# Local attention stream of a two-layer block: side jobs of a step moved to other units, and square and root jobs of ScalarE moved behind the unit's exponential

**Trace summary.** How to read it: one execution, slowest core, us unless ns; L and a number is a source line. 1 busy time by engine, 2 the same in 40 slices (tenths; PEclk the granted TensorE clock), 3 DMA queues, 4 the chain that set the end, 5 groups by cost and what they waited for, 6 DMA issues and landing times.

```text
span 2380.7 us, 38426 instructions; the slowest of 8 cores (2366.1 to 2380.7 us)
## 1 busy us (share of the span) xinstructions
PE 2121.9 (89%) x12720; PEld 1003.4 (42%) x12720; DVE 1192.3 (50%) x1690; ACT 947.8 (40%) x1625; POOL 764.9 (32%) x601
## 2 busy tenths in 40 slices
PE   4999999999996778879999999967878799999998
PEld 2443223233233455554444444434555444444443
DVE  3414777777766777874221112147778742211236
ACT  2413776666753565553210111045555532101121
POOL 1000134445555455542510310124444325103111
PEclk9999999999997999989999999979889899999999
DMA  9604301110124300013860345200000139503449
GB/s 214 175 1 101 68 1 36 36 36 36 37 68 127 100 13 15 12 40 67 139 105 1 59 75 101 47 25 15 12 14 14 40 65 146 98 1 62 80 139 308
DMA packets 53403, 162.32 MB, mean 68 GB/s; under 512 B 6016, under 2 KB 6784, under 8 KB 52704
## 3 DMA queue, kind: packets, MB, share of 16 engines
q0 software_dynamic: 30560, 90.19, 21.4%
q1 hardware_dynamic: 20352, 61.29, 7.9%
q10 hardware_dynamic: 2304, 8.39, 0.9%
HBM read 199.70 MB, written 25.17 MB: 94 GB/s over the span
## 4 chain that ended last, share of the span: by engine, by line
PE 75%; DVE 10%; issue 7%; DMA 5%; ACT 3%; DVEq 0%; POOL 0%; ACTq 0%; SPq 0%; POOLq 0%
PE psum L1615 25%; PE psum L1635 10%; PE psum L572 9%; PE psum L903 6%; PE psum L559 5%; PE psum L464 5%; PE psum L962 3%; PE psum L361 2%; PE psum L579 2%; PE psum L1047 2%; PE psum L1005 2%; DVE wst L629 2%; DMA sf<-scr_s 2%; DVE nm L1118 1%; DMA w<-wv_a 1%
## 5 line engine op out<-in xcount | busy, mean ns | idle before, releaser
L1615 PE MATMUL psum<-h2T,w1b 128*128 128x512 bf16 x2752 | 596.6, 379 | 3.7 <-DVE z L1754 3.1
L1615 PEld LDWEIGHTS psum<-h2T,w1b 128*128 128x128 bf16 x2752 | 268.5, 98 | 327.0 <-issue 5.6
L629 DVE TENSOR_SCALAR wst<-psum 128x1024 bf16<-128x1024 f32 x256 | 310.9, 1223 | 96.2 <-PE psum L559 96.1
L1687 ACT ACTIVATE gel<-psum,b1g 128x512 f32<-128x512 f32 (+1 forms) x176 | 111.3, 683 | 608.9 <-PE psum L1615 608.8
L692 ACT ACTIVATE wst<-psum 128x1024 bf16<-128x1024 f32 x256 | 258.2, 1021 | 142.9 <-PE psum L559 142.9
L1237 ACT ACTIVATE attn<-psum,nm 128x640 bf16<-128x640 f32 (+4 forms) x256 | 185.9, 726 | 247.3 <-DVE nm L1118 244.0
L572 PE MATMUL psum<-wst,va 128*128 128x512 bf16 x1024 | 269.0, 382 | 12.0 <-DVE us L636 8.5
L1741 DVE SCALAR_TENSOR_TENSOR h4a<-psum,b1a,gel 128x512 bf16<-128x512 f32 x136 | 96.0, 747 | 362.2 <-ACT gel L1687 361.8
L1635 PE MATMUL psum<-w2b,h4a 128*128 128x512 bf16 x1088 | 240.3, 380 | 0.0
L1005 PE MATMUL psum<-kz,qr 128*128 128x128 bf16 (+1 forms) x752 | 161.2, 263 | 78.6 <-DVE atT L1111 78.1
L1491 POOL DMA_DIRECT2D w1b<-w_f x88 | 48.5, 552 | 535.3 <-PE psum L1615 530.6
(11 more groups left out here) (119 smaller groups left out, 2722.2 us busy)
## 6 DMA issues: line engine op xcount, KB each, us to landing
w1b<-w_f POOLq DMA_DIRECT2D x84, 512.0 KB, 5.4
w2b<-w_f POOLq DMA_DIRECT2D x22, 512.0 KB, 9.3
xr<-x SPq DMA_DIRECT2D x16, 512.0 KB, 6.9
scr_xn<-xr ACTq DMA_DIRECT2D x16, 512.0 KB, 5.4
yx<-scr_xn SPq DMA_DIRECT2D x16, 512.0 KB, 3.4
scr_s<-yx SPq DMA_DIRECT2D x16, 512.0 KB, 2.6
z<-scr_xn SPq DMA_DIRECT2D x16, 512.0 KB, 7.5
xf<-x POOLq DMA_DIRECT2D x16, 512.0 KB, 7.1
```

What stands on the lines that cost most here:

```text
L629: e.tensor_scalar(ws[:, i % 4, :], bank(k, 2 * (ring_item(i) % 3), 2), 0.0, None, ALU.max).then_inc(s["ev_dve"], 1)
L1615: ins = e.matmul(pair[:, nch * 512:(nch + 1) * 512], w[:, kk, ag * 128:(ag + 1) * 128], h2T[:, kk, half * 1024 + nch * 512:half * 1024 + ( ...
```

**Timings so far.**

| | before |
|---|---|
| time, median of 3 | 2386.15 us (2384.55 to 2483.49) |
| profiled execution | 2382.22 us, span 2380.7 us (slowest core) |
| spans of the eight cores | 2366.1 to 2380.7 us |
| busy share of TensorE, VectorE, ScalarE, GpSimd | 89%, 50%, 40%, 32% |
| stream of layer 0, 840 to 1000 us: busy TensorE, VectorE, ScalarE, GpSimd | 128.26, 127.91, 94.45, 81.47 of 160 us; granted clock 0.91 |
| stream of layer 1, 1690 to 1850 us: the same | 129.71, 123.64, 91.80, 75.36 of 160 us; granted clock 0.88 |

**Reference program.**

```python
h = shift_token(x)
q, k, v = split(h @ wqkv)                 # 8 heads of 64
q = l2norm(q) * qs;  k = l2norm(k) * ksc
q, k = rotary_xpos(q, k)
sim  = einsum('bhwid,bhwjd->bhwij', 8 * q, look_around(k))
sim  = where((i < j) | (i > j + 512) | (j == -1), -max, sim)
out  = einsum('bhwij,bhwjd->bhwid', softmax(sim), look_around(v))
x = x + out @ wo
h = shift_token(x)
h = (h - h.mean(-1)) / sqrt(h.var(-1) + 1e-5) * lg + lb
# then the gated feed-forward part: h @ w1, gelu, @ w2, added to x
```

**Change tried.** In the stream, side jobs move to other units, on three engines, and buffer waits move with them. The projection of q and k is dealt out in four pieces over slots 2B to 4A instead of 1A to 3A, that of v goes from 0A and 0B to 5B and 6A; the transpose of z for tile a+2 is done in 1A of step a (before: 6A of the step before); q's and k's transpose goes from 4A to 2A (5A in the steps before the first tile); the output projection is split over 7B and the next step's 0A. On VectorE the residual goes from unit 0 to 1, the statistics of the layer norm from 1 to 2, the sums of squares, the scaling by the inverse norms and the sines one unit later each. On ScalarE the three jobs `l_rstd`, `square` and `r_norm` now stand behind the unit's exponential. The work itself is the same.

```diff
+def qk_slot(a):
+    return "5" if a < 0 else "2"
...
     def side(a, slot):
-        if is_tile(a + 2):
-            if slot in ("0A", "0B"):
-                v(a + 2, int(slot == "0B"))
-            elif slot in ("1A", "1B"):
-                qk(a + 2, 0, int(slot == "1B"))
-            elif slot in ("2B", "3A"):
-                qk(a + 2, 1, int(slot == "3A"))
-        if slot == "2A" and is_tile(a - 1):
+        if slot == "0A" and is_tile(a - 2):
+            out_project(a - 2, 1)
+        elif slot == qk_slot(a) + "A" and is_tile(a + 1):
+            qk_turn(a + 1)
+        elif slot == "3B" and is_tile(a - 1):
             o_turn(a - 1)
-        elif slot == "4A" and is_tile(a + 1):
-            qk_turn(a + 1)
-        elif slot == "6A" and is_tile(a + 3):
-            z_turn(a + 3)
-        elif slot in ("6B", "7B") and is_tile(a - 1):
-            out_project(a - 1, int(slot == "7B"))
         elif slot == "7A" and is_tile(a - 3):
             h_turn(a - 3)
+        elif slot == "7B" and is_tile(a - 1):
+            out_project(a - 1, 0)
+        if is_tile(a + 2):
+            if slot == "1A":
+                z_turn(a + 2)
+            for i in {"2B": (0, 1), "3A": (2, 3), "3B": (4, 5), "4A": (6, 7)}.get(slot, ()):
+                qk(a + 2, i)
+            if slot in ("5B", "6A"):
+                v(a + 2, int(slot == "6A"))
...
# t_vector, between evict(u) and top(u + 2)
-            if h == 0:
-                if is_tile(a - 2):
-                    residual(a - 2)
-                if is_tile(a - 1):
-                    o_norm(a - 1)
-            elif h == 1 and is_tile(a - 3):
+            if h == 0 and is_tile(a - 1):
+                o_norm(a - 1)
+            elif h == 1 and is_tile(a - 2):
+                residual(a - 2)
+            elif h == 2 and is_tile(a - 3):
                 l_stats(a - 3)
...
             elif h == 3 and is_tile(a - 3):
                 l_norm(a - 3)
-            elif h == 4 and is_tile(a + 2):
+            elif h == 5 and is_tile(a + 2):
                 squares(a + 2)
-            elif h == 5 and is_tile(a + 2):
+            elif h == 6 and is_tile(a + 2):
                 qk_norm(a + 2)
-            elif h == 6 and is_tile(a + 2):
-                sines(a + 2)
+            elif h == 7:
+                if is_tile(a + 2):
+                    sines(a + 2)
...
# t_scalar
             if h == 1 and is_tile(a + 2):
+                z_evict(a + 2)
...
+            elif h == 4 and is_tile(a - 1):
+                o_evict(a - 1)
+            elif h == 6 and is_tile(a + 2):
                 v_evict(a + 2)
...
-            elif h == 2:
-                if is_tile(a - 1):
-                    o_evict(a - 1)
-                if is_tile(a - 3):
-                    l_rstd(a - 3)
-            elif h == 3 and is_tile(a + 2):
+            elif h == 7 and is_tile(a - 3):
+                h_evict(a - 3)
+            if str(h) == qk_slot(a) and is_tile(a + 1):
+                qk_evict(a + 1)
+            if is_tile(a) and u + 2 < 128:
+                weights(u + 2)
+            if h == 2 and is_tile(a - 3):
+                l_rstd(a - 3)
+            elif h == 4 and is_tile(a + 2):
                 square(a + 2)
-            elif h == 4 and is_tile(a + 1):
-                qk_evict(a + 1)
             elif h == 5 and is_tile(a + 2):
                 r_norm(a + 2)
-            elif h == 6 and is_tile(a + 3):
-                z_evict(a + 3)
-            elif h == 7 and is_tile(a - 3):
-                h_evict(a - 3)
-            if is_tile(a) and u + 2 < 128:
-                weights(u + 2)
```

More of the change, by code:

```diff
@@ L891, in z_turn @@
         e.wait_ge(s["zb_set"], T0 + t + 1)
[L892 to L895, removed]
+        if t >= 6:
+            e.wait_ge(s["ht_ev"], T0 + t - 5)
+        elif t >= 1:
+            e.wait_ge(s["v_ev"], T0 + t)
         for kk in range(KT):
@@ L898, in z_turn, with project @@
         ins.then_inc(s["zt_mm"], 1)
-    def project(t, j, out, part):
-        for kk in range(4 * part, 4 * part + 4):
+    def project(t, j, out, kks):
+        for kk in kks:
             lo = 1 if kk < 4 else 0
@@ L908, in v, with qk @@
         if part == 0:
+            if t >= 3:
+                e.wait_ge(s["ot_ev"], T0 + t - 2)
+            elif t >= 1:
+                e.wait_ge(s["qt_ev"], T0 + t)
+        ins = project(t, 2, bank(k, 2), range(4 * part, 4 * part + 4))
+        if part:
+            ins.then_inc(s["v_mm"], 1)
+    def qk(t, i):
+        if i == 0:
             if t == 0:
                 e.wait_ge(s["wf_in"], 16 * (l + 1))
[L911 to L919, removed]
             e.wait_ge(s["zt_ev"], T0 + t + 1)
@@ L927, in qk @@
                 e.wait_ge(s["d_set"], T0 + t - 3)
-        ins = project(t, j, wide[:, j * 512:(j + 1) * 512], part)
-        if part:
+        j = i // 4
+        ins = project(t, j, wide[:, j * 512:(j + 1) * 512], range(2 * (i % 4), 2 * (i % 4) + 2))
+        if i % 4 == 3:
             ins.then_inc(s["qk_mm"], 1)
@@ L933, in o_turn @@
         e.wait_ge(s["on_set"], T0 + t + 1)
-        if t + 3 < NT:
-            e.wait_ge(s["v_ev"], T0 + t + 4)
+        if t + 2 < NT:
+            e.wait_ge(s["qt_ev"], T0 + t + 3)
         else:
@@ L943, in qk_turn @@
         e.wait_ge(s["tok_set"], T0 + t + 1)
-        if t >= 2:
-            e.wait_ge(s["ot_ev"], T0 + t - 1)
+        if t + 1 < NT:
+            e.wait_ge(s["zt_ev"], T0 + t + 2)
         else:
-            e.wait_ge(s["v_ev"], T0 + t + 2)
+            e.wait_ge(s["ht_ev"], T0 + t - 4)
         for kk in range(KT):
@@ L968, in h_turn @@
         e.wait_ge(s["l_set"], T0 + t + 1)
[L969 to L972, removed]
+        if t + 5 < NT:
+            e.wait_ge(s["v_ev"], T0 + t + 6)
         elif t + 3 < NT:
@@ L1090, in t_tensor @@
     weigh(127)
+    out_project(NT - 2, 1)
     return o_turn, out_project, h_turn
@@ L1197, in t_vector @@
                 l_norm(a - 3)
-            elif h == 4 and is_tile(a + 2):
+            elif h == 5 and is_tile(a + 2):
                 squares(a + 2)
-            elif h == 5 and is_tile(a + 2):
+            elif h == 6 and is_tile(a + 2):
                 qk_norm(a + 2)
-            elif h == 6 and is_tile(a + 2):
-                sines(a + 2)
-            elif h == 7 and l == 0 and -2 <= a <= 0:
-                if a == -2:
+            elif h == 7:
+                if is_tile(a + 2):
+                    sines(a + 2)
+                if l == 0 and a == -2:
                     y_stats(14)
                     y_stats(15)
-                y_finish((12, 14, 15)[a + 2])
+                    y_finish(12)
+                elif l == 0 and a in (0, 1):
+                    y_finish(14 + a)
             if is_tile(a) and u + 2 < 128:
@@ L1295, in t_scalar @@
             if h == 1 and is_tile(a + 2):
-                v_evict(a + 2)
-                if l == 0 and a < 0:
-                    y_rstd(16 + 2 * a)
-                    y_rstd(17 + 2 * a)
-            elif h == 2:
-                if is_tile(a - 1):
-                    o_evict(a - 1)
-                if is_tile(a - 3):
-                    l_rstd(a - 3)
-            elif h == 3 and is_tile(a + 2):
+                z_evict(a + 2)
+            elif h == 2 and l == 0 and a in (-2, -1):
+                y_rstd(16 + 2 * a)
+                y_rstd(17 + 2 * a)
+            elif h == 4 and is_tile(a - 1):
+                o_evict(a - 1)
+            elif h == 6 and is_tile(a + 2):
+                v_evict(a + 2)
+            elif h == 7 and is_tile(a - 3):
[7 more added lines that the diff above has]
+            elif h == 4 and is_tile(a + 2):
                 square(a + 2)
-            elif h == 4 and is_tile(a + 1):
-                qk_evict(a + 1)
             elif h == 5 and is_tile(a + 2):
                 r_norm(a + 2)
-            elif h == 6 and is_tile(a + 3):
-                z_evict(a + 3)
-            elif h == 7 and is_tile(a - 3):
-                h_evict(a - 3)
-            if is_tile(a) and u + 2 < 128:
-                weights(u + 2)
     return o_evict, l_rstd, h_evict
@@ L1384, in t_gpsimd @@
             e.wait_ge(s["tab_set"], 2 * (a + 4))
-        if l == 0 and a in (0, 1):
-            y_shift(e, k, 12 + 2 * a)
-            y_shift(e, k, 13 + 2 * a)
+        if l == 0 and a in (0, 2):
+            y_shift(e, k, 12 + a)
+            y_shift(e, k, 13 + a)
         if a == NT - 2:
```

**After the run.** New time over old: 1.0279, so slower.

| | before | after |
|---|---|---|
| time, median of 4 | 2387.53 us | 2453.37 us |
| ratio after to before, 95% interval | | 1.0279 (1.0255 to 1.0302) |
| span of the slowest core in the profiled execution | 2380.7 us | 2450.9 us |
| stream of layer 0, 840 to 1000 us: busy TensorE, VectorE of 160 us; granted clock | 128.26, 127.91; 0.91 | 124.09, 119.84; 0.90 |

The change made the kernel slower by 2.8%. The busy time of three engines over the whole span hardly moved (VectorE 1192.3 to 1193.0 us, ScalarE 947.8 to 946.7, GpSimd 764.9 to 764.7), so for them the 70.2 us that the span grew are waiting.

What follows compares the result with a forecast made beforehand. The prediction took VectorE to set the stream's pace: some 1.6 to 1.8 us more idle time a step, about 45 us over 28 steps, 2386 + 45 = 2431 us. It predicted 2430 us, range 2382 to 2470.

Steps and rivals of the forecast that it cites:

- the round trip behind the exponential: Stream step, VectorE waiting for ScalarE: about 1.25 us idle for norm roots, 1.3 for layer norm roots, 1.7 for squares.
- What bounds the stream: In the stream VectorE sets the pace; a step of 21.12 us gains only what VectorE's idle time of 3.2 us loses.
- The size of a step: VectorE idle 4.8 us a step instead of 3.2, some 1.6 to 1.8 us more; about 45 us over 28 steps.
- start and end of each stream: Outside the full steps, the start and end of each stream change by a few microseconds at most.
- The other side: Evened units keep TensorE ahead, hiding round trips; VectorE idle falls 2 us a step, 56 us, 2330 us; over 2% faster 0.08.

**Why the prediction was right, and what it missed.**

The prediction was a step longer by 1.6 to 1.8 us, 2431 us in all, in a range of 2382 to 2470; measured were 2453.37 us. To slower by over 2%, which came, it gave a chance of 0.45, a little less than to within 2%. The kernel became slower because three ScalarE jobs (the layer norm's roots, the squares and the norms' roots) now stand behind an exponential that itself waits for VectorE's row maximum, and VectorE waits for each of them, for the norms' roots as before and for the other two anew: its waits for ScalarE rose from 34.2 to 95.7 us in 28 steps. With the three jobs alone put back ahead of the exponential the changed kernel took 2345.04 us, 108 us less.

- **The main cause, the round trip behind the exponential**: the prediction counted three waits, of about 1.3 us for the layer norm's roots, 1.7 for the squares and 1.25 for the norms' roots. The changed kernel shows 1.29, 1.41 (and 0.15 before the eviction ahead of it) and 1.22 us. In each case VectorE's job stands in the next unit, and ScalarE's part cannot start until VectorE's maximum has been through the exponential; VectorE has about 1.2 us of other work in the 2.4 to 2.9 us that this takes. That this order is the cause was shown both ways: besides the 108 us won back, in the kernel before, the square alone put behind the exponential cost 42.6 us and made VectorE wait 1.66 us a step (15.6 of the 42.6 us are something else, a small job of VectorE that took longer beside GpSimd). The Trainium skill, "PSUM — Partial Sum Buffer", section "Engine vs sequencer instructions", calls the queues of ScalarE and VectorE strict first-in, first-out; the trace agrees: the square, whose projection TensorE had left behind by 1003.05 us, before the maximum at 1003.42, started only at 1005.18, behind the exponential's last part.
- **What bounds the stream**: the prediction let VectorE set the pace, so that a step gains or loses what VectorE's idle time does. As a sum this held: over 28 steps the idle time grew by 54.1 us and the steps by 56.8. But VectorE did not set the pace alone: of its 135.4 us of idle time before the change, 96.7 were waits for TensorE, which in turn waits for VectorE's evictions (35.5 us from 840 to 1120 us).
- **The size of a step, in part luck**: 45 us were forecast for 28 steps; 24.1 us in layer 0 (without the one wait for a transfer) and 17.8 in layer 1 were measured, 41.9 us. The forecast was 4.8 us of idle time a step instead of 3.2; the mean over the 28 steps was 6.2 (without that wait) instead of 4.8. The step that the 3.2 us were read from was one of the shorter ones, and the new step has waits for TensorE that the prediction did not have, 0.88 and 0.31 us at the end of the step shown. By its terms the waits for ScalarE were to grow by 3.0 us a step and the others to shrink by 1.4; measured were 2.2 and 0.8. The mechanism was right; that these errors cancel to nearly the forecast difference was luck.
- **The term that was mis-sized**: "start and end of each stream change by a few microseconds at most". They changed by 28.6 us. Of these 15.0 are one wait of VectorE in the step of tile 3 of layer 0: the last two rows of the first attention were normalized and shifted a step later, their stores held SyncE's queue, the loads of z behind them and the transfer that shifts z came late (issued at 814.29 instead of 788.96). With these rows put back alone the changed kernel took 2434.48 us, 19 less; with the ScalarE jobs ahead already, 16 less. The prediction did not follow a job on VectorE and GpSimd to the queue that waits for it. Why the transfer landed only some 16 us after its issue was not taken apart. The Trainium skill, "DMA: Bandwidth & Descriptors", section "Rules for kernel authors", advises to issue a DMA early and wait for it late; the trace agrees on the price: issued at 788.96 the transfer was waited for by nobody at 807.27, issued at 814.29 it held VectorE until 830.18.
- **The ends of the streams**: 6.6 and 4.9 us of the 28.6 are the last steps of the two layers (17.3 to 23.8 us and 18.5 to 23.3). They come with the dealing out of the side jobs: with the ScalarE jobs ahead of the exponential and the late rows put back, the last steps still took 23.3 and 23.8 us. VectorE waits there 3.31 and 2.85 us for the transfer that shifts z, and 3.58 and 4.24 us instead of 0.90 before the last residual, whose output projection is now split around the last unit. This was read from the trace; no run shows which of the moves makes each wait.
- **The other side**: the prediction gave 2330 us as the best case, if the evened units hid the round trips and VectorE's idle time fell by 2 us a step. In the changed kernel the trips were not hidden. With the jobs ahead of the exponential and the transfer in time, the dealing out alone did what that case says: VectorE's idle time in 28 steps fell from 135.4 to 72.5 us, 2.2 a step, and the kernel took 2329.09 us, 2.4% less than before. The change was thus opposite parts: side jobs spread over the units, worth some 57 us; an order on ScalarE that cost over 100; and a late transfer, 16 to 19. The prediction had the first two as one sum of 45 us; by these runs they come to 105 less 57, or 48 us.

**What to carry to other kernels.**

In a pipeline over engines that run in program order, a side job is priced by the trip that its consumer waits for, not by its duration: count from the bounding engine's last instruction ahead of the trip to its use, and subtract the work that it has in between. A short job placed in the time in which its engine waits anyway is nearly free (the square ahead of the exponential delayed it by 0.09 us); behind the instruction that waits, it inherits that wait. And when work is moved by a step, follow also the queue that stores its result, down to what is queued behind. Read a step's idle time from the mean over many steps: here one step shown grew by 2.9 us and the mean step by 1.5.

**What the runs showed of the hardware that was not expected.**

Taking the three waits for ScalarE out of the changed kernel gave more than their sum: 1.29, 1.41 and 1.22 us make 3.9 us, the step shown fell by 4.5. VectorE's idle time in the step accounts for it: it fell from 5.96 to 1.43 us, by 3.49 in waits for ScalarE (0.43 is left) and by 1.04 in waits for TensorE. The largest of these, 0.88 and 0.31 us at the end of the changed kernel's step, stand behind four matmuls of the output projection that took 1.86 us; with the ScalarE jobs ahead the same four took 1.02:

```profile
1012.98 1.86 PE L971 MATMUL psum<-wo,oT 128*128 128x512 bf16 x4
1014.64 0.74 PE L1054 MATMUL psum<-ident,attn 128*128 128x128 bf16 x5
```

```profile
996.22 1.02 PE L971 MATMUL psum<-wo,oT 128*128 128x512 bf16 x4
997.08 0.44 PE L1054 MATMUL psum<-ident,attn 128*128 128x128 bf16 x5
```

TensorE's granted clock was 0.50 around the first two rows (1012.75 to 1016.50 us) and 1.00 around the other two (994.50 to 998.50): the lower of its two levels, 1.2 GHz, and the higher, 2.4 GHz. By the trace most of those two waits comes from the clock; no run separated it. From 840 to 1000 us the granted clock was 0.91 before, 0.90 after and 1.00 with the dealing out alone.

In the changed kernel, in the last units of layer 0, five transposes took 0.69 us behind a wait of 1.28 us; the same five in the kernel with the dealing out alone took 0.44 us behind a wait of 1.36 us:

```profile
1127.22 0.69 PE L1054 MATMUL psum<-ident,attn 128*128 128x128 bf16 x5 [1.28 <-ACT attn L1246]
```

```profile
1056.67 0.44 PE L1054 MATMUL psum<-ident,attn 128*128 128x128 bf16 x5 [1.36 <-ACT attn L1245]
```

So the length of the one wait ahead does not tell the level: the granted clock was 0.50 from 1122 to 1128 us in the changed kernel and 1.00 from 1054.2 to 1057.5 in the other.

VectorE's small scaling of the sums of squares (128x16) took 0.17 us where no instruction of GpSimd was running at its start. Where one was, the scaling ended 0.02 to 0.05 us behind that instruction (about 0.1 us in two steps of the changed kernel), so its time was what GpSimd had left to do: 0.29 us in most steps of the kernel before, 0.98 in most with the square alone moved behind the exponential, 0.52 in most with the dealing out alone.
